# First stage of a masked-product and gated-product kernel in another order, with the residual loads on ScalarE's queue

**Trace summary.** One profiled execution on the slowest core, in us unless ns is written; L12 is line 12 of the kernel. 1 busy time (PEld: TensorE's weight loads), 2 busy tenths in 40 slices (PEclk: granted clock), 3 DMA queues, 4 the chain that ended last, 5 costly groups with the idle time before them and its releaser, 6 DMA issues.

```text
span 2031.3 us, 27593 instructions; the slowest of 8 cores (2020.3 to 2031.3 us)
## 1 busy us (share of the span) xinstructions
PE 1913.8 (94%) x8828; PEld 858.5 (42%) x8828; DVE 1312.2 (65%) x2126; ACT 314.8 (15%) x352; POOL 349.3 (17%) x263
## 2 busy tenths in 40 slices
PE   3777788699999999999999999999999999999998
PEld 1333233244444444444444444444444444444443
DVE  3444366666767676666677667666667666776664
ACT  4443310011111111111111111111111111111110
POOL 0000011212121111211112111121112111121121
PEclk8788899799999999999999999999999999999999
DMA  8833633654444555444444455445444444554440
GB/s 234 254 130 140 207 99 124 196 152 150 143 139 139 161 167 156 150 154 155 141 140 142 131 161 166 156 156 156 151 139 147 133 139 155 166 157 155 156 152 30
DMA packets 103390, 308.58 MB, mean 152 GB/s; under 512 B 11728, under 2 KB 11984, under 8 KB 103248
## 3 DMA queue, kind: packets, MB, share of 16 engines
q1 hardware_dynamic: 84240, 272.93, 43.6%
q10 hardware_dynamic: 19008, 33.88, 4.4%
HBM read 273.21 MB, written 33.55 MB: 151 GB/s over the span
## 4 chain that ended last, share of the span: by engine, by line
PE 88%; DMA 5%; DVE 3%; issue 2%; ACT 1%; POOL 0%; DVEq 0%; SPq 0%; POOLq 0%; ACTq 0%
PE pb L449 41%; PE pb L462 39%; PE pb L376 4%; DMA ring<-wbp 2%; PE pb L420 1%; PE pb L385 1%; DMA ring<-xa 1%; DMA out<-xres 1%; PE pb L391 1%; PE pb L392 1%; ACT xn L998 0%; DMA xres<-xa 0%; DMA ring<-ap_ 0%; DVE sb L605 0%; DMA ring<-wp 0%
## 5 line engine op out<-in xcount | busy, mean ns | idle before, releaser
L449 PE MATMUL pb<-xn,wbuf 128*128 128x512 bf16 x4096 | 896.7, 380 | 3.3 <-DVE wbuf L679 3.3
L462 PE MATMUL pb<-xn,wbuf 128*128 128x512 bf16 x3712 | 826.4, 381 | 5.6 <-ACT wbuf L1007 5.6
L449 PEld LDWEIGHTS pb<-xn,wbuf 128*128 128x128 bf16 x4096 | 399.1, 98 | 483.1 <-issue 11.1
L462 PEld LDWEIGHTS pb<-xn,wbuf 128*128 128x128 bf16 x3712 | 362.1, 98 | 441.8 <-issue 14.6
L605 DVE TENSOR_TENSOR sb<-wbuf 128x512 f32<-128x512 bf16 x256 | 230.4, 900 | 160.1 <-ACT wbuf L1007 119.5
L1099 POOL TENSOR_TENSOR xres<-xres,gbuf 128x512 f32<-128x512 f32 x128 | 190.6, 1489 | 789.2 <-DVE gbuf L806 782.8
L1093 POOL TENSOR_TENSOR gbuf<-gbuf,rbc 128x512 f32<-128x512 f32 x128 | 155.3, 1215 | 889.3 <-ACT gbuf L1026 889.3
L1007 ACT CAST wbuf<-ring 128x1024 bf16<-128x1024 f32 x128 | 133.3, 1041 | 667.9 <-POOL xres L1099 371.5
L1026 ACT ACTIVATE gbuf<-gbuf,cf_sb 128x512 f32<-128x512 f32 x128 | 92.3, 722 | 857.6 <-DVE gbuf L792 857.5
L608 DVE TENSOR_TENSOR sb<-sb 128x256 f32<-128x256 f32 x256 | 158.9, 621 | 27.4 <-DVE sb L605 1.0
L679 DVE TENSOR_TENSOR wbuf<-ring,texp 128x1024 bf16<-128x1024 f32 x128 | 156.7, 1227 | 6.2 <-DMA ring<-wp 5.9
(11 more groups left out here) (97 smaller groups left out, 449.7 us busy)
## 6 DMA issues: line engine op xcount, KB each, us to landing
ring<-wbp SPq DMA_DIRECT2D x128, 512.0 KB, 4.6
ring<-mkp SPq DMA_DIRECT2D x128, 512.0 KB, 4.8
ring<-wp SPq DMA_DIRECT2D x128, 512.0 KB, 4.9
ring<-xa SPq DMA_DIRECT2D x64, 512.0 KB, 5.5
xres<-xa SPq DMA_DIRECT2D x128, 256.0 KB, 4.1
out<-xres ACTq DMA_DIRECT2D x128, 256.0 KB, 2.9
ring<-ap_ SPq DMA_DIRECT2D x4, 512.0 KB, 6.7
ring<-bp SPq DMA_DIRECT2D x4, 512.0 KB, 6.4
```

What stands on the lines that cost most here:

```text
L449: mm = eng.matmul(pb[g % 6][:], w[:, kc * 128:(kc + 1) * 128], xq(t, kc), start=kc == 0, stop=kc == NK - 1)
L462: eng.matmul(pb[g % 6][:], w[:, kc * 128:(kc + 1) * 128], xq(t, kc), start=kc == 0, stop=False)
```

**Starting point.**

| | us |
|---|---|
| time before, median of 3 runs | 2033.52 (2031.03 to 2034.96) |
| the profiled execution, own time | 2032.99 |
| its span, slowest core (core 1) | 2031.3 |
| spans of the 8 cores | 2020.3 to 2031.3 |
| PE busy | 1913.8 (94%) |
| DVE busy | 1312.2 (65%) |
| ACT busy | 314.8 (15%) |
| POOL busy | 349.3 (17%) |
| chain that ended last, by engine | PE 88%, DMA 5%, DVE 3%, issue 2%, ACT 1% |
| HBM traffic | 273.21 MB read, 33.55 MB written |

**Reference program.**

```python
def _layernorm(x, axis=-1, eps=1e-5):
    m = jnp.mean(x, axis=axis, keepdims=True)
    v = jnp.var(x, axis=axis, keepdims=True)
    return (x - m) / jnp.sqrt(v + eps)

# x: [2, 8192, 4096] f32; weight, W_base: [4096, 4096] f32; mask: [4096, 4096] int32
def attn(data, weight, mask):            # blocks of 32 x 32
    block_mask = mask.reshape(nb, 32, kb, 32).astype(jnp.float32).sum(axis=(1, 3)) > 0
    elem_mask = jnp.repeat(jnp.repeat(block_mask, 32, axis=0), 32, axis=1)
    return jnp.einsum('bsk,nk->bsn', data, weight * elem_mask)

def ffn(x, ...):                         # 4 active experts of 16, rank 8
    y = jnp.einsum('bth,oh->bto', x, W_base) + b_base
    z = jnp.einsum('bth,erh->bter', x, lora_A[active])
    contribs = jnp.einsum('bter,eor->bteo', z, lora_B[active]) * 2.0
    logits = (jnp.einsum('bth,eh->bte', x, router_W) + router_b)[..., active]
    alpha = jax.nn.softmax(jnp.log(domain_prior[active] + 1e-12) + logits, axis=-1)
    return y + jnp.einsum('bteo,bte->bto', contribs, alpha)

xn = _layernorm(x)
out = x + attn(xn, weight, mask) * jax.nn.silu(ffn(xn, ...))
```

**Change tried.** The silus of tiles 0 to 2 move from the end of each round to behind the last cast of x. The ring loads all of x before the masks of tile 0, whose reductions move into the end of round 3. Squares have four buffers in turn. The residual loads move from SyncE's to ScalarE's queue, each behind a store. The constants have two semaphores. In the rounds some normalization steps are at other pairs, and one split of a weight sum is ahead of the evacuations of s(2, t).

```diff
+NQ = 4
...
-    for t in (1, 2):
+    for t in (1, 2, 3):
         for j in range(NP):
             put("x", t, j)
     for q in range(4):
         put("m", 0, q)
-    for j in range(NP):
-        put("x", 3, j)
...
-    sqb = [xres[0][:].bitcast(BF16), xres[1][:].bitcast(BF16)]
+    sqb = [xres[0][:].bitcast(BF16), xres[1][:].bitcast(BF16),
+           gbuf[:, 3 * TB:4 * TB].bitcast(BF16), gbuf[:, 7 * TB:8 * TB].bitcast(BF16)]
...
-    init = S("consts_landed")
+    init_s = S("selection_consts_landed")
+    init_c = S("consts_landed")
...
# sync_program: the loads in order
-        for t in (1, 2):
+        for t in (1, 2, 3):
             for j in range(NP):
                 load_x(t, j)
-        for q in range(4):
-            load_m(0, q)
-        for j in range(NP):
-            load_x(3, j)
-        for q in range(4):
-            load_w(0, q)
-        for i in (1, 2):
+        for i in range(NU):
             for q in range(4):
                 load_m(i, q)
-            for t in range(3):
-                load_res(i - 1, t)
             for q in range(4):
                 load_w(i, q)
-            load_res(i - 1, 3)
         for i in range(NU, NN):
-            if i == NU:
-                for t in range(3):
-                    load_res(i - 1, t)
             for q in range(4):
                 load_wb(i, q)
                 load_m(i, q)
-                if q == (3 if i == NU else 1):
-                    load_res(i - 1, 3)
             for q in range(4):
                 load_w(i, q)
-            for t in range(3):
-                load_res(i, t)
-        load_res(NN - 1, 3)
...
# tensor_program
-        eng.wait_ge(init, 64)
...
             if j == 9:
                 eng.wait_ge(lz_d, 9)
+                eng.wait_ge(init_c, 32)
...
-                if j == 4:
+                if j == 5:
                     bcast_mean(t - 1)
...
-                if j == 14 and t == 3:
-                    mask_sum(0)
...
         sq_pair(3, 15)
+        mask_sum(0)
         s_chunks(0, 0, 0, 10)
...
# vector_program
-            if n >= 2:
-                eng.wait_ge(sq_mm, n - 1)
+            if n >= NQ:
+                eng.wait_ge(sq_mm, n - NQ + 1)
...
-                if j == 5:
+                if j == 6:
                     fin_rstd(t - 1)
-                if j == 6:
                     fin_logits(t - 1)
-                if j == 9:
+                if j == 8:
                     fin_alpha(t - 1)
                 if j == 11:
                     fin_zw(t - 1)
-                if 12 <= j < 15:
-                    y_evac(j - 12, t - 1)
-            if t == 2:
-                for q in range(4):
-                    mask_red(0, q)
-            if t == 3:
-                texp_evac(0)
+                if j >= 13:
+                    y_evac(j - 13, t - 1)
+                if t == 3 and j >= 12:
+                    mask_red(0, j - 12)
+        texp_evac(0)
...
         sums_evac(sum_s(2), wms[:, 2:3])
+        split_tile(sum_y(NU))
         for t in range(NT):
             s_evac(2, t)
-        split_tile(sum_y(NU))
...
# scalar_program: store(i, t) is now followed by
+            if NX <= m + 2 < NN * NT:
+                load_res(m + 2)
+
+        def load_res(m):
+            i, t = m // NT, m % NT
+            if m >= NX:
+                eng.wait_ge(out_st[m % NX], 16 * (m // NX))
+            elif m < 2:
+                eng.wait_ge(sq_mm, NT * NP)
+            else:
+                eng.wait_ge(bc_mm, 2 * NT)
+            eng.dma_start(out=xres[m % NX][:],
+                          in_=d_xa[t, i // 2][:, (i % 2) * TB:(i % 2 + 1) * TB]
+                          ).then_inc(xr_ld[m % NX], 16)
...
         for t in range(1, NT):
             for j in range(NP):
                 cast_x(t, j)
-                if j == 5:
+                if j == 4:
                     fin_sqrt(t - 1)
                 if j == 8:
                     fin_exp(t - 1)
-            for i in range(NU):
-                silu(i, t - 1)
         fin_sqrt(3)
         fin_exp(3)
-        for i in range(NU):
-            silu(i, 3)
+        for m in range(NX):
+            load_res(m)
+        for t in range(NT):
+            for i in range(NU):
+                silu(i, t)
```

More of the change, by code:

```diff
@@ L298, in load_ab @@
                           ).then_inc(ring_ld[n % NR], 16)
[L300 to L310, removed]
         for q in range(4):
@@ L390, in sq_pair @@
             eng.wait_ge(sq_d, n + 1)
-            eng.matmul(stat[:], lq, sqb[n % 2][:, 0:512], start=False, stop=False)
-            eng.matmul(stat[:], lq, sqb[n % 2][:, 512:1024], start=False, stop=j == NP - 1
+            eng.matmul(stat[:], lq, sqb[n % NQ][:, 0:512], start=False, stop=False)
+            eng.matmul(stat[:], lq, sqb[n % NQ][:, 512:1024], start=False, stop=j == NP - 1
                        ).then_inc(sq_mm, 1)
@@ L683, in square @@
             eng.wait_ge(ring_us[slot("x", t, j)], emptied("x", t, j))
-            if n >= 2:
-                eng.wait_ge(sq_mm, n - 1)
+            if n >= NQ:
+                eng.wait_ge(sq_mm, n - NQ + 1)
             v = xn[:, (t * NK + 2 * j) * TB:(t * NK + 2 * j + 2) * TB]
-            eng.tensor_tensor(sqb[n % 2][:, 0:1024], v, v, ALU.mult).then_inc(sq_d, 1)
+            eng.tensor_tensor(sqb[n % NQ][:, 0:1024], v, v, ALU.mult).then_inc(sq_d, 1)
         T = misc[:].rearrange("p (c w) -> p c w", w=128)
@@ L817, in vector_program @@
         steps["sg"] = 0
-        eng.wait_ge(init, 64)
+        eng.wait_ge(init_s, 32)
         eng.tensor_copy(actf, acti[:]).then_inc(sel_d, 1)
@@ L905, in vector_program @@
                 if j == 3:
+                    if t == 1:
+                        eng.wait_ge(init_c, 32)
                     fin_mean(t - 1)
-                if j == 5:
+                if j == 6:
                     fin_rstd(t - 1)
-                if j == 6:
                     fin_logits(t - 1)
-                if j == 9:
+                if j == 8:
                     fin_alpha(t - 1)
@@ L1032, in store @@
             eng.dma_start(out=d_out[i, t], in_=xres[m % NX][:]).then_inc(out_st[m % NX], 16)
[L1034 to L1037, removed]
+            if NX <= m + 2 < NN * NT:
[11 more added lines that the diff above has]
+                          ).then_inc(xr_ld[m % NX], 16)
+        eng.dma_start(out=selc, in_=d_sel).then_inc(init_s, 16)
+        eng.dma_start(out=acti[:], in_=d_act).then_inc(init_s, 16)
+        eng.dma_start(out=cb[:], in_=d_cb).then_inc(init_c, 16)
+        eng.dma_start(out=cf[:], in_=d_cf).then_inc(init_c, 16)
         for q in range(4):
```

**Outcome.** Faster: a run takes 3.6% less time than it did.

The changed kernel takes 1960.74 us (median of 4 runs, 1959.78 to 1961.64) against 2033.03 us before (median of 4): 72.3 us less, a ratio of 0.9644 with a 95% interval of 0.9628 to 0.9661.

What follows compares the result with a forecast made beforehand. TensorE was taken to set the time, with nothing to win from 398 us on. Gains of 35 us in the rounds, less 4 for masks, plus 24 in the startup tiles made 55 us: 2033.5 to 1978 us, range 1960 to 2000.

Steps and rivals of the forecast that it cites:

- 35 less 4: Before the startup tiles: 16 us cast waits, 13 us normalization waits and 6 us clock gained, less 4 us for masks.
- With the silus behind the last cast I take all of the 15.8 us of cast waits away: Rounds of x: silus behind the last cast and x ahead of the masks remove all 15.8 us of TensorE's cast waits.
- The mean broadcast one pair later, the alpha step one pair earlier, and four buffers: about 13 of 16 us: Rounds of x: moved steps and four square buffers remove about 13 of 16 us waiting for diagonal and scaled z rows.
- 16 + 13 = 29: Rounds of x: holes to go, 16 us of cast waits and 13 us of diagonal and z-row waits.
- Fewer holes should return about 6 us: Rounds of x: TensorE's granted clock, 0.82 in 162 to 226 us, recovers with fewer holes, about 6 us gained.
- Plus 4 us for the masks of tile 0: End of round 3: masks of tile 0 reduced next to the first masked product cost 4 us.
- 16 + 8 = 24 us in the startup tiles: Startup tiles, 318 to 398 us: 8 of 24 us of holes stay, 16 go; the clock gives 8 back.
- The other side: 29 later tiles: residual loads waiting for stores hold back ScalarE, 3 us each, 87 us, ending at 2065 us; slower 0.03.
- counted as nothing: First stage: splitting the constants' semaphore gains nothing, since that stage waits for its loads.

**Why the prediction was right, and what it mis-sized.**

Forecast were 1978 us in a range of 1960 to 2000 and faster with 0.94; 1960.7 us was measured, just inside. The direction was right, and so was the place: of the 73.0 us that core 1 gained, 65.2 lie before y of tile 3 and the rest in the first 50 us behind its start. The sum was 17 us off, and the main cause was given to the wrong part. That the time still fell inside the range was in part luck: up to s of tile 0 the forecast had 31 us of gain (35 less 4) and 58.3 were measured, and from there on it had 24 us and 14.7 were measured, so an error of 27 us was made smaller by one of 9 us the other way.

**The main cause.** Of the 72.3 us, the second pair of square buffers carries most. VectorE squares each pair of x into a buffer, and TensorE sums it from there. With only two of the four buffers taken back, the changed kernel took 2008.7 us, 47.9 us more. Without that pair the rest of the change does little in the rounds: with two buffers and every other part of it, the first masked product began on core 1 only 9.7 us earlier than before (258.4 us against 268.1), and with four it began at 209.8 us. Four buffers in the kernel before, with nothing else, were not run. With two buffers, square n writes the buffer of square n - 2, whose matmuls TensorE issues behind the x matmuls of pair n + 1. So VectorE stood in front of the squares for 89.1 us of the 161 us of rounds from the first mean broadcast on, and reached each normalization step only when TensorE was about to ask for it. With four it stood there for 33 us of 110, never over 1.5 at once. A step behind a waiting square waits too: the cast of the z rows started at 191.1 us, 6.8 us after its operand was there, right behind a square. By the Trainium skill ("TensorE: Matmul & The Clock Gate", "Architectural detail: the array is 16× 32×32, not 1× 128×128") ScalarE and VectorE are strictly first in, first out, and this trace agrees. ScalarE, which does sqrt and exp between its casts, stood behind VectorE in turn, and the casts came late.

**"With the silus behind the last cast I take all of the 15.8 us of cast waits away": the attribution failed.** The waits went, but the silus had at most a share in them: with the silus back in the rounds the kernel took 1967.5 us, 6.7 us more, and TensorE waited 4.4 us for casts though ScalarE waited 25.8 us at the silus. Idle time of ScalarE, behind a ring of loaded buffers and casts done ahead, costs little. With two buffers and the silus out of the way, in turn, 12.4 us of cast waits came back. There ScalarE waited 54.9 us for the input of the sqrt and 32.4 us for that of the exp. What held the casts was the tie through sqrt and exp as much as the silus.

**"The mean broadcast one pair later, the alpha step one pair earlier, and four buffers: about 13 of 16 us": right in its sum for these two waits and short in what it counted.** All 16 us went, and 4.6 us of waits for the cast z rows, 0.8 for the second diagonal and 2.3 for a square too, which the sum left out: the holes of the rounds shrank by 38.7 us, from 41.2 to 2.5, where 16 + 13 = 29 were forecast. The places are not seen to have a part in it: with the steps back at their old pairs and four buffers the kernel took 1960.2 us.

**"Fewer holes should return about 6 us" of clock: the term that was mis-sized most.** It was 18 us: for as many recorded matmuls TensorE was busy for 135.6 us of the rounds before and 117.3 us after, and the granted clock rose from 0.88 to 1.00. The forecast read the clock of one round (0.82 in 162 to 226 us) and took a part of it. With two buffers alone the clock was 0.88, with two and the old places of the steps 0.94. The Trainium skill ("TensorE: Matmul & The Clock Gate", "What's actually happening") has 1.2 and 2.4 GHz as the two levels of this gate; the traces agree in direct matmul gaps of 0.43 us behind a hole and 0.22 us otherwise.

**"Plus 4 us for the masks of tile 0": right in sign, too large.** TensorE waits 0.6 and 1.9 us there, against 1.5 us before. With the masks ahead of the last block of x again the kernel took 1965.5 us, so the move gained about 4.7 us on the whole, which the intervals hardly resolve.

**"16 + 8 = 24 us in the startup tiles": too much.** From s of tile 0 to the end, 14.7 us were gained. TensorE stood for 31.9 us of it before and for 21.1 us after, so the holes gave 10.8 us, not 16, and the busy time fell by 3.9 us, where the clock was to give 8. The mechanism was right for part of it: with the residual loads back in SyncE's queue the kernel took 1971.3 us, 10.6 us more, and a wait of 6.3 us for the masks returned. Not foreseen was that the split of a weight sum, moved ahead of four evacuations, seems to have its own part: the 7.8 us wait for the weight sum of tile 3 stayed away in that run too. The split was not run alone.

**The other side**, residual loads holding back ScalarE in each of the 29 later tiles, didn't come: from y of tile 3 on, 1648.3 us with the loads on ScalarE's queue and 1648.6 us with them on SyncE's. The Trainium skill ("Trainium Kernel Development and Optimization", "Key Constraints") has it that issuing transfers from several engines only saves the sequencer's time to issue. Here the gain lay elsewhere: in the waits that stand in front of other loads in the same queue.

Put back one by one, silus 6.7, masks 4.7, buffers with places 40.7, residual loads 10.6, the parts add up to 62.7 of 72.3 us. The rest is left to the moved split and to what the parts do together. The two semaphores for the constants, counted as nothing, were not run alone, but the rounds begin only 1.3 us earlier: TensorE's wait of 14.8 us for the constants is gone, and its waits for casts of the first weights and of x grew from 23.3 to 40.2 us.

**What to carry to other kernels.**

When engines pass small steps to each other, look first for the buffer that ties them: an engine that is busy for 42% and waits for most of the rest in front of one line, as VectorE here, is tied there, and everything queued behind that line is late. Give the buffer depth before moving steps about; here the places of the steps made no difference clear of the noise with depth, and no gain without it. The longest wait of an engine may cost little when loaded buffers stand between it and TensorE (of the silus, with 36.3 us of waits before, the new place is worth 6.7 us once there are four square buffers): judge it by what TensorE waits for, and add the clock, which here gave back half as much as the holes.

**What was not expected.**

The waits for the diagonal and the z rows (8.4, 7.8, 4.6 and 0.8 us) came out the same to the tenth in the kernel before and with two buffers and the old places. So these waits follow the order of the work and the buffers, and not where the silus or the masks stand. And with all 8 cores at dense matmuls, the granted clock of the changed kernel's profiled execution is 1.00 on each core from 310 to 1940 us.
